# State space kernel: the low powers of two heads side by side with zeros, one product of all 128 rows for both

### What is the reference?

```python
x = L0_attn_x                                   # (4, 1024, 128)
xn = _layernorm(x)
x = x + s4d(xn, ...) + top2_experts(xn, ...)    # layer 0
xn = _layernorm(x)
x = x + attention(xn, ...) + dense_experts(xn, ...)   # layer 1

def _s4d_kernel(log_A_real, A_imag, C_re, C_im, log_dt, length):   # H, N = 128, 64
    A = -jnp.exp(log_A_real) + 1j * A_imag
    dtA = jnp.exp(log_dt)[:, None] * A
    Ct = (C_re + 1j * C_im) * (jnp.exp(dtA) - 1.0) / A
    V = jnp.exp(dtA[:, :, None] * l[None, None, :])     # l = 0 .. 1023
    return 2.0 * jnp.real(jnp.einsum('hn,hnl->hl', Ct, V))
```

### Which lines change?

The low table holds one half of the heads at a time. A new buffer `low_two`, filled with zeros by GpSimd at the start, takes for every head column the low powers of the upper 64 states in its first 32 columns and those of the lower 64 in the next 32; two ScalarE copies per half of the tables place them (`place_low`). One product of 128 rows and 64 columns then does both heads. VectorE makes the low table before the high one, with a signal after each, by a shared helper. The copies and stores out of PSUM follow the new order of heads. ScalarE's splits of weights 4 and 5 now come after the copies of chunk 1, those of 6 and 7 after the copies of chunk 3 (before: 4 and 5 after chunk 0, 6 and 7 after chunk 1).

```diff
@@ -148,7 +148,7 @@
         ones = tmp("ones", [P, P])
         phase.close()
         early_region.close()
-        k_out = prod[0:LO, 0:4].rearrange("p a w -> p (a w)").rearrange("p (s f c l) -> p s f c l", s=2, f=2, c=CH)
+        k_out = prod[0:LO, 0:4].rearrange("p a w -> p (a w)").rearrange("p (s c f l) -> p s c f l", s=2, f=2, c=CH)
         blank = prod[:, 4:6].rearrange("p a w -> p (a w)")[:, 0:4 * RW].rearrange("p (t r) -> p t r", t=4)
         xt = prod[:, 6:8]
         k_nat = prod[:, 0:2].rearrange("p a b -> p (a b)")
@@ -185,9 +185,10 @@
         slot_f = tmp("slot_f", [P, 2, T])
         expert_f = tmp("expert_f", [P, NC])
         base = tmp("base", [P, 7, NB, HH])
-        low = tmp("low", [P, 2, HH, LO])
+        low = tmp("low", [P, 2, HC, LO])
+        low_two = tmp("low_two", [P, 2, HC, 2, LO])
         high = tmp("high", [P, 2, HH, LO])
-        half_way = tmp("half_way", [P, 8, HC, LO // 2])
+        half_way = tmp("half_way", [P, 4, HC, LO // 2])
         tk = tmp("tk", [P, 9 * T * E + 4 * T])
         fwd0 = acc[:, 0:G // 2].rearrange("p t (r f) -> p t r f", r=2)
         phase.close()
@@ -286,6 +287,7 @@
         decay_done = sem("decay_done")
         phase_done = sem("phase_done")
         tables_done = sem("tables_done")
+        low_placed = sem("low_placed")
         k_mm_done = sem("k_mm_done")
         k_copied = sem("k_copied")
         k_stored = [sem(f"k_stored{i}") for i in range(2)]
@@ -597,6 +599,7 @@
                                     pattern=[[-1, P]], channel_multiplier=1).then_inc(ident_done, 1)
             nc.gpsimd.iota(blank[:, :, P:P + 1].bitcast(mybir.dt.int32), pattern=[[1, 4], [1, 1]], base=ROWS,
                            channel_multiplier=4).then_inc(blank_done, 1)
+            nc.gpsimd.memset(low_two[:], 0.0).then_inc(pool_step, 1)
             nc.gpsimd.affine_select(out=before[:], in_=before[:], compare_op=ALU.is_gt, fill=0.0, base=0,
                                     pattern=[[1, P]], channel_multiplier=-1).then_inc(ident_done, 1)
             nc.gpsimd.iota(ids(slice(0, T)), pattern=id_pattern(T), base=0, channel_multiplier=B).then_inc(ids_done, 1)
@@ -777,12 +780,13 @@
                     act_e.wait_ge(k_mm_done, 2 * c + half + 1)
                     if c >= 2 and half == 0:
                         act_e.wait_ge(k_stored[c % 2], 32 * (c // 2))
-                    copy(k_out[:, c % 2, half], ps[0:LO, k_bank(c) + half].rearrange("p (a b) -> p a b", a=CH)).then_inc(k_copied, 1)
+                    copy(k_out[:, c % 2, half * CH // 2:(half + 1) * CH // 2],
+                         ps[0:LO, k_bank(c) + half].rearrange("p (a f b) -> p a f b", f=2, b=LO)).then_inc(k_copied, 1)
                 act_e.wait_ge(k_copied, 2 * c + 2)
                 for half in range(2):
                     heads = half * HH + c * CH
                     act_e.dma_start(kernel_dram[heads:heads + CH].rearrange("j m n -> m j n"),
-                                    k_out[:, c % 2, half]).then_inc(k_stored[c % 2], 16)
+                                    k_out[:, c % 2, :, half]).then_inc(k_stored[c % 2], 16)
 
             for e in range(2):
                 w0_high(e)
@@ -793,15 +797,31 @@
             nc.scalar.activation(base[:, 5], base[:, 0], ACT.Sin, scale=TWO_PI / 2).then_inc(base_done, 1)
             act_e.wait_ge(base_done, 3)
             nc.scalar.activation(base[:, 5], base[:, 5], ACT.Square).then_inc(base_done, 1)
+            def place_low(d):
+
+                act_e.wait_ge(pool_step, 5)
+                act_e.wait_ge(tables_done, 2 * d + 1)
+                if d:
+                    act_e.wait_ge(k_mm_done, 4)
+                for half in range(2):
+                    states = slice(half * N, (half + 1) * N)
+                    last = copy(low_two[states, :, :, half], low[states])
+                last.then_inc(low_placed, 2)
+
             for n in range(6, 16):
                 if n in (8, 12):
                     w0_high(n // 4)
                 spectrum_copy(n)
-            for c in range(KC):
+            place_low(0)
+            for c in range(2):
                 k_copy(c)
-                if c < 2:
-                    for e in range(2 * c + 4, 2 * c + 6):
-                        w0_high(e)
+            for e in range(4, 6):
+                w0_high(e)
+            place_low(1)
+            for c in range(2, 4):
+                k_copy(c)
+            for e in range(6, 8):
+                w0_high(e)
 
 
             act_e.wait_ge(k_t_done, 1)
@@ -1211,45 +1231,48 @@
                 v1 = step.mark(tt(k(5), k(3), k(1), mul))
                 need(v1)
 
+            def times_power(a, b_, x, y, i, hs, flip):
+
+                c, s = (base[:, v, i, hs].unsqueeze(2).broadcast_to(x[:, :, a].shape) for v in (5, 6))
+                t = lambda j: half_way[:, j, :, a]
+                step.mark(tt(t(0), x[:, :, a], c, mul))
+                step.mark(tt(t(2), x[:, :, a], s, mul))
+                v1 = step.mark(tt(t(1), y[:, :, a], s, mul))
+                v2 = step.mark(tt(t(3), y[:, :, a], c, mul))
+                need(v1)
+                step.mark(tt(x[:, :, b_], t(0), t(1), add if flip else sub))
+                need(v2)
+                if flip:
+                    return tt(y[:, :, b_], t(3), t(2), sub)
+                return tt(y[:, :, b_], t(2), t(3), add)
+
             def doublings(d):
 
                 hs = slice(d * HC, (d + 1) * HC)
-                re, im, g0, g1 = low[:, 0, hs], low[:, 1, hs], high[:, 0, hs], high[:, 1, hs]
+                re, im, g0, g1 = low[:, 0], low[:, 1], high[:, 0, hs], high[:, 1, hs]
+                one, two = slice(0, 1), slice(1, 2)
+                if d:
+                    dve.wait_ge(low_placed, 2)
+                step.mark(nc.vector.memset(re[:, :, one], 1.0))
+                step.mark(nc.vector.memset(im[:, :, one], 0.0))
+                step.mark(nc.vector.tensor_copy(re[:, :, two], base[:, 5, 0, hs].unsqueeze(2)))
+                step.mark(nc.vector.tensor_copy(im[:, :, two], base[:, 6, 0, hs].unsqueeze(2)))
+                step.mark(nc.vector.tensor_copy(g0[:, :, one], CTR[:, hs].unsqueeze(2)))
+                v = step.mark(ts(g1[:, :, one], CTI[:, hs].unsqueeze(2), -1.0, None, mul))
+                for n in range(1, 5):
+                    need(v)
+                    last = times_power(slice(0, 1 << n), slice(1 << n, 2 << n), re, im, n, hs, False)
+                    if n < 4:
+                        v = step.mark(last)
+                    else:
+                        last.then_inc(tables_done, 1)
+                dve.wait_ge(tables_done, 2 * d + 1)
                 for n in range(5):
-                    a, b_ = slice(0, 1 << n), slice(1 << n, 2 << n)
-                    wide_ = lambda i, v: base[:, v, i, hs].unsqueeze(2).broadcast_to((P, HC, 1 << n))
-                    tmp_ = lambda i: half_way[:, i, :, a]
-                    c, s = wide_(n, 5), wide_(n, 6)
-                    if n == 0:
-                        step.mark(nc.vector.memset(re[:, :, a], 1.0))
-                        step.mark(nc.vector.memset(im[:, :, a], 0.0))
-                        step.mark(nc.vector.tensor_copy(re[:, :, b_], c))
-                        step.mark(nc.vector.tensor_copy(im[:, :, b_], s))
-                        step.mark(nc.vector.tensor_copy(g0[:, :, a], CTR[:, hs].unsqueeze(2)))
-                        v = step.mark(ts(g1[:, :, a], CTI[:, hs].unsqueeze(2), -1.0, None, mul))
-                        need(v)
+                    last = times_power(slice(0, 1 << n), slice(1 << n, 2 << n), g0, g1, n + 5, hs, True)
+                    if n < 4:
+                        need(step.mark(last))
                     else:
-                        step.mark(tt(tmp_(0), re[:, :, a], c, mul))
-                        step.mark(tt(tmp_(1), im[:, :, a], s, mul))
-                        step.mark(tt(tmp_(2), re[:, :, a], s, mul))
-                        v_low = step.mark(tt(tmp_(3), im[:, :, a], c, mul))
-                    c, s = wide_(n + 5, 5), wide_(n + 5, 6)
-                    step.mark(tt(tmp_(4), g0[:, :, a], c, mul))
-                    step.mark(tt(tmp_(5), g1[:, :, a], s, mul))
-                    step.mark(tt(tmp_(6), g1[:, :, a], c, mul))
-                    v_high = step.mark(tt(tmp_(7), g0[:, :, a], s, mul))
-                    if n:
-                        need(v_low)
-                        step.mark(tt(re[:, :, b_], tmp_(0), tmp_(1), sub))
-                        step.mark(tt(im[:, :, b_], tmp_(2), tmp_(3), add))
-                    need(v_high)
-                    v = step.mark(tt(g0[:, :, b_], tmp_(4), tmp_(5), add))
-                    if n < 4:
-                        v = step.mark(tt(g1[:, :, b_], tmp_(6), tmp_(7), sub))
-                        need(v)
-                    else:
-                        need(v)
-                        tt(g1[:, :, b_], tmp_(6), tmp_(7), sub).then_inc(tables_done, 1)
+                        last.then_inc(tables_done, 1)
 
```

(14 more changed lines are left out.)

### What does the profiler show before the change?

How to read it: one execution, slowest core, us unless ns; L and a number is a source line. 1 busy time by engine, 2 the same in 40 slices (tenths; PEclk the granted TensorE clock), 3 DMA queues, 4 the chain that set the end, 5 groups by cost and what they waited for, 6 DMA issues and landing times.

```text
span 897.1 us, 12854 instructions
## 1 busy us (share of the span) xinstructions
PE 795.5 (89%) x4080; PEld 627.5 (70%) x4080; DVE 632.2 (70%) x1367; ACT 577.7 (64%) x1043; POOL 233.8 (26%) x296
## 2 busy tenths in 40 slices
PE   7966544998789992889999999999999999999997
PEld 7526533665556541877999987888888888888885
DVE  7699626878845578839777766677777777777676
ACT  5842112443345444626656659999999999999985
POOL 0077771467766665092000000000000000000000
PEclk9986556999999996569999999999999999999999
DMA  8534651666566256140000002222211222212222
GB/s 273 204 135 149 212 174 52 211 177 188 178 175 196 82 90 117 43 135 11 7 1 1 1 2 74 50 48 49 49 47 47 47 50 46 51 46 52 47 77 64
DMA packets 79276, 82.03 MB, mean 91 GB/s; under 512 B 10944, under 2 KB 63552, under 8 KB 78976
## 3 DMA queue, kind: packets, MB, share of 16 engines
q1 hardware_dynamic: 68224, 67.52, 26.1%
q0 software_dynamic: 6784, 13.44, 5.9%
q10 hardware_dynamic: 4224, 0.52, 0.4%
HBM read 57.76 MB, written 23.70 MB: 91 GB/s over the span
## 4 chain that ended last, share of the span: by engine, by line
PE 53%; DVE 7%; ACT 3%; issue 2%; POOL 1%; ACTq 0%; POOLq 0%; DVEq 0%
PE ps L1563 17%; PE ps L1564 17%; PE ps L1565 16%; PE ps L1798 3%; ACT xn L868 2%; POOL y_rows L648 1%; DVE stats L1381 1%; DVE sm L1430 1%; DVE mid L956 1%; DVE mid L960 1%; DVE xn L1401 0%; DVE pt_lo L1450 0%; PE ps L1824 0%; DVE xt_lo L1407 0%; DVE mid L958 0%
## 5 line engine op out<-in xcount | busy, mean ns | idle before, releaser
L1536 DVE TENSOR_TENSOR hid_lo<-hid,hid_hi 128x512 fp32r<-128x512 f32 x256 | 176.3, 691 | 86.6 <-ACT hid_hi L935 83.9
L934 ACT ACTIVATE hid<-ps,b_sb 128x512 f32<-128x512 f32 x256 | 178.2, 696 | 21.1 <-PE ps L1565 3.3
L935 ACT ACTIVATE hid_hi<-ps,b_sb 128x512 fp32r<-128x512 f32 x256 | 176.8, 691 | 0.0
L1563 PE MATMUL ps<-hid_hi,w_lo 128*128 128x512 f32 x256 | 100.0, 391 | 1.8 <-DVE hid_lo L1536 1.8
L1563 PE MATMUL ps<-xt_hi,w_lo 128*128 (+1 forms) x256 | 100.3, 392 | 0.0
L1565 PE MATMUL ps<-xt_hi,w_hi 128*128 (+1 forms) x256 | 99.7, 389 | 0.0
L1565 PE MATMUL ps<-hid_hi,w_hi 128*128 128x512 f32 x256 | 99.7, 389 | 0.0
L1564 PE MATMUL ps<-xt_lo,w_hi 128*128 (+1 forms) x256 | 99.6, 389 | 0.0
L1564 PE MATMUL ps<-hid_lo,w_hi 128*128 128x512 f32 x256 | 99.6, 389 | 0.0
L648 POOL DMA_INDIRECT y_rows<-yo,row_of x76 | 80.2, 1055 | 67.8 <-issue 61.9
L606 POOL DMA_INDIRECT x_slots<-xn,slot x64 | 69.3, 1082 | 62.1 <-DVE expert_of L1170 42.9
(11 more groups left out here) (320 smaller groups left out, 1771.9 us busy)
## 6 DMA issues: line engine op xcount, KB each, us to landing
gate_row<-gates_dram SPq DMA_DIRECT2D x64, 256.0 KB, 4.8
wc<-w_split SPq DMA_DIRECT2D x19, 682.0 KB, 5.1
x_slots<-prod SPq DMA_DIRECT2D x11, 520.0 KB, 11.3
w_split<-wc SPq DMA_DIRECT2D x8, 682.0 KB
xc<-x_slots SPq DMA_DIRECT2D x19, 260.0 KB, 2.7
acc<-y_rows POOLq DMA_DIRECT2D x16, 256.0 KB, 6.3
acc<-w SPq DMA_DIRECT2D x16, 256.0 KB, 2.7
wd<-w SPq DMA_DIRECT2D x19, 192.0 KB, 3.8
```

The lines of the kernel that those rows point to most:

```text
L934: nc.scalar.activation(hid1[:, u % 4], ps[:, u % 4], ACT.Gelu_apprx_tanh, bias=b1_sb[:, u:u + 1])
L935: nc.scalar.activation(hid1_hi[:, u % 4], ps[:, u % 4], ACT.Gelu_apprx_tanh, bias=b1_sb[:, u:u + 1]).then_inc(hid1_done, 1)
L1536: tt(hid1_lo[:, u % 4], hid1[:, u % 4], hid1_hi[:, u % 4].bitcast(F32), sub).then_inc(hid1_lo_done, 1)
L1563: mm(dst, a_lo, b_hi, start=first, stop=False)
```

### How fast was the old version?

| | |
|---|---|
| device time, median of three | 899.85 us |
| the profiled execution | 898.92 us, span 897.1 us |
| TensorE matmul busy | 795.5 us (89%) |
| VectorE busy | 632.2 us (70%) |
| ScalarE busy | 577.7 us (64%) |
| GpSimd busy | 233.8 us (26%) |
| mean granted TensorE clock | 0.926 |

### What was predicted before the run?

The prediction took the chain product kernel, khat, first expert chunk as the bound: the late last split store delays the kernel's load, its data land 5 to 6 us later, and 899.9 + 5.1 gives 905 us, range 898 to 908.

### Faster or slower?

Change in run time: +0.28%.

The changed kernel took 901.61 us against 899.22 us of the kernel before in the same series (medians of 42 runs each); the ratio is 1.0028, 95% interval 1.0019 to 1.0037, some 2.5 us slower. The profiled execution took 899.42 us, its span is 897.6 us; single runs of either kernel spread over 6 to 7 us, so the two profiles are used for where things stand inside them, and the ratio for how much slower it is.

A forecast was written before the change was run, and what follows sets the result against it.

The forecast's parts named there:

- no product time is saved at an equal clock: TensorE's products: 128 new ones stream 64 columns at 0.21 us instead of 0.106, so four heads' chunks stay 27 us.
- the clock would stay at 0.50: TensorE during the products: clock taken as 0.50; only a rise under 128-row products saves, about 4 us per 13.6 us run.
- The likeliest case, 905 us: Whole kernel: first chunk 5 to 6 us later, 899.9 + 5.1 = 905 us; slower by over 0.2% given 0.65.
- A clock that rises: Rival at TensorE's products: last split store about 2 us later, kernel's stores through sooner, about 900 us; no separate chance given.
- The sum for the low clock: SyncE's queue: last split store near 114.4, kernel's load about 122.9, data landing 5 to 6 us later, total +5.1 us.
- The placing copies: Added ScalarE copies of 2048 elements a partition: about 2.2 us each, 4.4 a half, the first pair hidden behind the high tables.
- the second pair would delay the products by 2 us: Second placing pair on ScalarE: done about 97.0, where the products now start at 95.0, so +2 us.
- the loss is paid one to one at the start of the first chunk: Kernel's load at 116.99: whatever delays it is paid one to one; the first chunk comes 5 to 6 us later.
- the prediction's reason: ScalarE's last two weight splits move behind the last kernel copy (about 111); last split store near 114.4 instead of 106.3.

The follow-up runs named there:

- 32-column kernel: The changed kernel, still with 128 rows, but with 256 products of 32 columns, one for each head: 902.78 us against 900.27, ratio 1.0034.

### Why was the prediction right in direction and wrong in size?

**The main cause.** The change brings the products' end forward by 4 us, but their end is not what sets the start of the expert chunks; the last of the eight weight splits is. SyncE loads the first experts' weights only when its store has landed, and the convolution kernel behind them, on the same DMA queue. That split ran at 107.91 us in the changed kernel and at 104.61 before; the first weight load went from 112.14 to 115.69, the kernel reached TensorE at 126.55 instead of 123.26, and the first chunk resumed 1.92 us later, for a time 0.28% (2.5 us) longer. That the gate is this split was shown in the changed kernel with its last two splits back ahead of the last kernel copies: with two instructions on VectorE moved forward, which freed the buffers for the last raw weights earlier, the split ran at 99.57 instead of 106.80, the first chunk resumed 5.5 us earlier, and the ratio to the kernel before fell from 1.0022 to 0.9968, with the products later, not earlier. The earlier split also let out the kernel copies that stood behind it on ScalarE, so that the two ways by which it delays, the weights' queue and the kernel's own stores, are moved together there. The products gate in turn where the splits stand behind them at the low clock (the new order alone made the old kernel 0.64% slower), and once the splits are early (SyncE then waited 5.7 us for the kernel's stores).

**That no product time is saved at an equal clock.** Right. With 64 rows and the clock at 0.50, 16 products of 64 columns took 3.41 us, 0.213 us each, twice the 0.106 of 32 columns. (The 83 records in 4 us from which the prediction read its products include some that only reach into that stretch; 78 begin in it. The sum does not hang on it.) The Trainium skill, "TensorE: Matmul & The Clock Gate", section "Why this matters for your kernels", says that a single product of 32 rows takes as long as one of 128. At the low clock the traces agree for 64 rows: from the start of the first product to the copy of the first 16, it was 3.65 us with 128 rows and 3.65 with 64.

**That the clock would stay at 0.50 was the step that failed.** The likeliest case, 905 us, was summed on it. With 128 rows the clock was granted in full 5 us after the first run of products began and 3 us after the second, and both runs of products ended 3 to 4 us early. With the same kernel, order and number of columns but 64 rows it stayed at 0.50, and the time was 1.0074 of the kernel before (907.94 us against 900.27), against 1.0028 with 128 rows: the higher clock is worth 0.46%, about 4 us, in this order of splits. The Trainium skill, in the same page's "Part 1", says that the throttled clock is the default and activity releases it; the trace agrees with the two levels, 0.50 and 1.00 of 2.4 GHz, but being busy was not enough here, since products of 64 rows without a gap never raised it. A clock that rises was a rival in the prediction, at about 900 us, and should have had the larger share. It put the last split's store about 2 us later. The kernel copies let the last two splits start at 106.05, which would have put the last one 2.2 us later than before; it waited 1.09 us more for its raw weights, ran 3.3 us later, and the time was 2.5 us longer.

**The sum for the low clock** held fairly well, though small: +5.1 us forecast, +6.7 measured with 64 rows. The last split was to be stored at 114.4, and the last two stores went out from 114.45; the kernel's load was put at 122.9 and went out at 124.37. What was small was the way from there: the data were taken to land 5 to 6 us later than before, but the kernel was turned at 132.71 instead of 123.26, 9.45 us later, since its load, close behind the weights' on one queue, took 8.3 us to its use instead of 6.3.

**The placing copies** were put at 2.2 us each and took 1.9. That the second pair would delay the products by 2 us came about at the low clock, where 64 rows had the pair done at 97.2 and the second run begin at 97.3. It did not in the changed kernel, since the products of the first half ended at 86.3 at the higher clock and the pair was done by 93.0, before the second tables at 95.6.

**That the loss is paid one to one at the start of the first chunk** held in sign and order, not to the us: resumed 1.92 us late the changed kernel measured +2.5 us, resumed 6.56 us late with the order alone +5.8, resumed 8.65 us late with 64 rows +6.7, resumed 3.65 us early with the raw weights earlier -2.9. Each start is from one profile, and single runs spread over more than these differences.

**What stays open.** With the last two splits back in their old place the changed kernel still measured 1.0022 (1.0008 to 1.0036), so the late place of these two splits, the prediction's reason, is not by itself the cause: the last split waited until 106.80 there too. Why it is late is not shown. The trace puts that wait down to the arrival of its raw weights; the same instruction also waits for the store of split 5, issued next to that request, and no run separates the two. In the three profiles of kernels whose ScalarE keeps the order of before, the split came 7.0 to 7.6 us after the request (98.37 to 105.95, for one); in the four with the placing copies and the request at its old place it came 8.4 to 10.1 us after it. The separate tables are not it (1.0003 alone, 0.9987 to 1.0019). In the changed kernel, stores of the convolution kernel fall into that stretch, but not in the one with the splits put back. In the packets a tail can be seen: the last 8 of the 128 packets of the last raw weights began at 104.8 to 106.2 us in the changed kernel, when the others had all begun by 104.0. Such a tail also stands in the profile of the old kernel with the order alone (104.5 to 105.5), which has neither placing copies nor zero fill, and not in that of the 32-column kernel, which has both (all begun by 104.9), so that, as far as single profiles show, these two don't make it by themselves. Whether the placing copies, the place of splits 4 and 5 or the zero fill makes the arrival later was not tried one by one.

### What carries over to other kernels?

Before a stage is made faster, ask whether its end is the last thing that its reader waits for: here TensorE finished 4 us earlier and waited 7 us longer for data whose load stood behind unrelated stores in one engine's order. When a change also moves work between the gaps of another engine, follow what that work feeds; here the split of the last weights, 0.77 us of work, decided the start of the next stage, and 128 products saved did not. A gate is best found by moving it with as little else as possible; here that took two instructions on VectorE. And a load's place in its queue counts as much as the time of its issue: behind small loads that were still under way a load took 4 us longer here, though no run moved them alone.

### What did the runs show of the hardware that was not expected?

Products of 64 rows and 32 columns, and of 64 rows and 64 columns, kept TensorE busy without a gap for over 13 us at a granted clock of 0.50. With 128 rows, at 64 or at 32 columns, it went to 1.00 within the second 4 us stretch (0.79 and 0.76 there), and a product of 64 columns went from about 0.21 us to 0.11. The 512 KB load of the convolution kernel took 4.3 us from issue to its first use when the small loads issued ahead of it on its queue, 768 packets of at most 512 bytes, were through, and 8.35 us when 655 of them had still to begin.
